# Feed-forward stage: the row scaling moves to the head of GpSimd's step, and four engines take a step's work in another order

### Which function is being tuned?

```python
h = shift_token(x)
q, k, v = split(h @ wqkv)                 # to 8 heads
q = q / clip(norm(q), 1e-12) * qs         # l2norm, the same for k
q, k = rotary_xpos(q, k)
o = local_attention(q, k, v)              # softmax over the own and the preceding window
x = x + o @ wo
h = layernorm(shift_token(x))
a, g = split(h @ w1 + b1)
x = x + (a * gelu(g)) @ w2 + b2
```

### What was edited?

Of the feed-forward block: GpSimd scales f_p first in the step, with the small per-sequence work after it, and f_rot, f_rn and f_qk last; the four refining operations behind each power are gone, the output of the power is used as it is; the power for the layer norm moves from the end of step m = 3 to the next step m = 0. VectorE turns the heads ahead of its copy of the transposed probabilities, takes the maximum with a constant tile in place of a tensor_scalar, and inverts the sums before it adds to y. ScalarE copies f_v and does the first four exponentials ahead of its copy of f_pT, and moves f_oT after f_qT and f_kT. TensorE projects v before the transposes of the probabilities, transposes q and k before it mixes values, does the first two chunks of the MLP's up projection after the mixing, then the scores, then joins the heads. Of attention A: the output projection is taken in round 1 instead of 2, and its addition to x in round 2 instead of 3.

```diff
@@ attention A, TensorE
-                if lt == 2 and done >= 2:
+                if lt == 1 and done >= 2:
                     out_project(s - 2, True)
@@ attention A, VectorE
-                if lt == 3 and done >= 2:
+                if lt == 2 and done >= 2:
                     add_to_x(s - 2)
@@ feed-forward, GpSimd
-        def power_root(out, v, n, done, count):
...
         def step(m, a, b, s2, c, ln, mlp, nxt):
+            if c is not None:
+                pool.wait_ge(f_inverted, upto(c.g))
+                tt(f_p[:, c.par, :, :], f_p[:, c.par, :, :],
+                   f_rsum[:, c.par, :].unsqueeze(2).broadcast_to([P, HF, P]), ALU.mult).then_inc(f_p_ready, 1)
+            if m == 0 and mlp is not None:
+                pool.wait_ge(f_lv_ready, upto_b(mlp.g))
+                pool.wait_ge(f_hn_ready, upto_b(mlp.g - 1, LT))
+                tt(f_rstd[:, :], f_lv[:, :], f_power[:, 0:LT], ALU.pow).then_inc(f_rstd_ready, 1)
...
                 tt(f_rot[:, :], f_rc[:, :], f_rs[:, :], ALU.add).then_inc(f_rotated, 1)
                 pool.wait_ge(f_ss_ready, upto(a.g))
-                power_root([f_rn[:, n, :] for n in range(4)], f_ss[:, 1, :], 16, f_rn_step, upto(a.g - 1, 5))
-                pool.wait_ge(f_rn_step, upto(a.g, 5))
+                tt(f_rn[:, :], f_ss[:, 1, :], f_power[:, :], ALU.pow).then_inc(f_rn_ready, 1)
...
-            if s2 is not None:
-                pool.wait_ge(f_inverted, upto(s2.g))
-                tt(f_p[:, s2.par, :, :], f_p[:, s2.par, :, :],
...
@@ feed-forward, TensorE
                 project_qk(a, b, s2, h)
+                project_v(a, h)
             if c is not None:
                 transpose_probs(m, c, mlp)
-            if a is not None:
-                project_v(a, h)
+            if b is not None:
+                transpose_qk(a, b)
             if c is not None:
                 mix_values(m, c, mlp)
+            if m == 1 and mlp is not None:
...
+                mlp_up(mlp, 1, f_gate_full, (0, 1))
+            if m == 2 and mlp is not None:
...
+                mlp_up(mlp, 0, f_value_full, (0, 1))
+            if m == 3 and nxt is not None:
+                turn_x(nxt)
             if b is not None:
-                transpose_qk(a, b)
+                scores(b)
             if c is not None:
                 join_heads(a, c)
...
             if m == 1 and mlp is not None:
-                mlp_up(mlp, 1, f_gate_full)
+                mlp_up(mlp, 1, f_gate_full, (2,))
...
@@ feed-forward, ScalarE: f_pT copy behind f_v and exps(s2, 0); f_oT copy behind f_qT and f_kT
@@ feed-forward, VectorE
-            ts(f_ss[:, 1, :], f_ss[:, 0, :], L2_EPS, None, ALU.max).then_inc(f_ss_ready, 1)
+            tt(f_ss[:, 1, :], f_ss[:, 0, :], f_eps[:, :], ALU.max).then_inc(f_ss_ready, 1)
...
             if s2 is not None:
                 mask_and_min(s2)
+            if a is not None:
+                turn_heads(a)
             if c is not None:
                 dve.wait_ge(f_pv, upto(c.g - 1))
                 dve.wait_ge(f_pT_full[0], upto(c.g))
...
+            if a is not None:
+                sum_squares(a)
             if m == 0 and mlp is not None:
                 normalize(mlp)
-            if a is not None:
-                turn_heads(a)
-                sum_squares(a)
```

More of the change, by code:

```diff
@@ L547, in program @@
     f_power = sb("f_power", [P, 16])
+    f_eps = sb("f_eps", [P, 16])
     f_xin = sb("f_xin", [P, LT, DIM])
@@ L551, in program @@
     f_ss = sb("f_ss", [P, 2, 16])
-    f_rn = sb("f_rn", [P, 4, 16])
+    f_rn = sb("f_rn", [P, 16])
     f_rc = sb("f_rc", [P, 2 * INNER])
@@ L571, in program @@
     f_lv = sb("f_lv", [P, LT])
-    f_rstd = sb("f_rstd", [P, 4, LT])
+    f_rstd = sb("f_rstd", [P, LT])
     f_hn = sb("f_hn", [P, LT, DIM])
@@ L597, in program @@
     F_CONST = 4
-    F_ZEROS = 5
+    F_ZEROS = 6
     f_qk_full, f_squared, f_turned = tile_sem("f_qk_full"), tile_sem("f_squared"), tile_sem("f_turned", 3)
-    f_summed, f_ss_ready, f_rn_step = tile_sem("f_summed"), tile_sem("f_ss_ready"), tile_sem("f_rn_step", 5)
+    f_summed, f_ss_ready, f_rn_ready = tile_sem("f_summed"), tile_sem("f_ss_ready"), tile_sem("f_rn_ready")
     f_rotated, f_normed = tile_sem("f_rotated"), tile_sem("f_normed")
@@ L613, in program @@
     f_h_left, f_shift_loaded = batch_sem("f_h_left"), starting("f_shift_loaded", 32)
-    f_stats, f_lv_ready, f_rstd_step = batch_sem("f_stats", 2 * LT), batch_sem("f_lv_ready"), batch_sem("f_rstd_step", 5)
+    f_stats, f_lv_ready, f_rstd_ready = batch_sem("f_stats", 2 * LT), batch_sem("f_lv_ready"), batch_sem("f_rstd_ready")
     f_hn_ready, f_hnT_full, f_hnT_moved = batch_sem("f_hn_ready", LT), batch_sem("f_hnT_full"), batch_sem("f_hnT_moved")
@@ L714, in pool_ffn @@
         for n, buf in enumerate((f_hT[DIM // 2:P, 0:1], f_kT[:, :, 0:WINDOW], f_vb[:, :, :], f_h[0:1, 0, DIM // 2:DIM],
-                                 f_power[:, :])):
-            nc.gpsimd.memset(buf, -0.5 if n == 4 else 0.0).then_inc(f_zeros, 1)
+                                 f_power[:, :], f_eps[:, :])):
+            nc.gpsimd.memset(buf, (0.0, 0.0, 0.0, 0.0, -0.5, L2_EPS)[n]).then_inc(f_zeros, 1)
             pool.wait_ge(f_zeros, F_ZEROS * call + n + 1)
@@ L748, in step @@
         def step(m, a, b, s2, c, ln, mlp, nxt):
+            if c is not None:
[6 more added lines that the diff above has]
+                tt(f_rstd[:, :], f_lv[:, :], f_power[:, 0:LT], ALU.pow).then_inc(f_rstd_ready, 1)
+                hold(pool, f_shift_loaded, 32 * (mlp.g + 2))
+                hold(pool, f_h_left, upto_b(mlp.g))
+                rows = y[:, bass.ts(mlp.y, LT), :]
+                tt(rows, rows, f_b2[:, mlp.layer, :].unsqueeze(1).broadcast_to([P, LT, DIM]), ALU.add).then_inc(f_y_biased, 1)
+            if m == 2 and nxt is not None:
+                fetch(nxt)
             if m == 3 and ln is not None:
@@ L757, in step @@
                 pool.wait_ge(f_ss_ready, upto(a.g))
-                power_root([f_rn[:, n, :] for n in range(4)], f_ss[:, 1, :], 16, f_rn_step, upto(a.g - 1, 5))
-                pool.wait_ge(f_rn_step, upto(a.g, 5))
+                tt(f_rn[:, :], f_ss[:, 1, :], f_power[:, :], ALU.pow).then_inc(f_rn_ready, 1)
+                pool.wait_ge(f_rn_ready, upto(a.g))
                 pool.wait_ge(f_rotated, upto(a.g))
@@ L762, in step @@
                 tt(f_qk[:, :].rearrange("p (h d) -> p h d", d=DF), f_rot[:, :].rearrange("p (h d) -> p h d", d=DF),
-                   f_rn[:, 1, :].unsqueeze(2).broadcast_to([P, 16, DF]), ALU.mult).then_inc(f_normed, 1)
-            if s2 is not None:
-                pool.wait_ge(f_inverted, upto(s2.g))
-                tt(f_p[:, s2.par, :, :], f_p[:, s2.par, :, :],
[L767 to L778, removed]
+                   f_rn[:, :].unsqueeze(2).broadcast_to([P, 16, DF]), ALU.mult).then_inc(f_normed, 1)
         ffn_loop(pool, call, step)
@@ L871, in turn_normed, with mlp_up @@
             last.then_inc(f_hnT_full, 1)
-        def mlp_up(mlp, half, full):
-            for n, (at, w) in enumerate(CHUNKS):
+        def mlp_up(mlp, half, full, chunks):
+            for n in chunks:
+                at, w = CHUNKS[n]
                 mm(ps[0:w, PROBS + n, :], f_w1[:, mlp.layer, half * HID + at:half * HID + at + w], f_hnT[:, :],
@@ L903, in step @@
                 project_qk(a, b, s2, h)
+                project_v(a, h)
             if c is not None:
                 transpose_probs(m, c, mlp)
-            if a is not None:
-                project_v(a, h)
+            if b is not None:
+                transpose_qk(a, b)
             if c is not None:
                 mix_values(m, c, mlp)
+            if m == 1 and mlp is not None:
+                pe.wait_ge(f_hid_ready, upto_b(mlp.g - 1, 3))
+                pe.wait_ge(f_hnT_moved, upto_b(mlp.g))
+                mlp_up(mlp, 1, f_gate_full, (0, 1))
+            if m == 2 and mlp is not None:
+                pe.wait_ge(f_gelued, upto_b(mlp.g, 3))
+                mlp_up(mlp, 0, f_value_full, (0, 1))
+            if m == 3 and nxt is not None:
+                turn_x(nxt)
             if b is not None:
-                transpose_qk(a, b)
+                scores(b)
             if c is not None:
@@ L916, in step @@
             if m == 1 and mlp is not None:
-                pe.wait_ge(f_hid_ready, upto_b(mlp.g - 1, 3))
-                pe.wait_ge(f_hnT_moved, upto_b(mlp.g))
-                mlp_up(mlp, 1, f_gate_full)
+                mlp_up(mlp, 1, f_gate_full, (2,))
             if m == 2 and mlp is not None:
-                pe.wait_ge(f_gelued, upto_b(mlp.g, 3))
-                mlp_up(mlp, 0, f_value_full)
+                mlp_up(mlp, 0, f_value_full, (2,))
             if m == 3 and mlp is not None:
                 mlp_down(mlp)
[L925 to L928, removed]
         pe.wait_ge(f_zeros, F_ZEROS * (call + 1))
@@ L960, in step @@
                                      ACT.Square).then_inc(f_squared, 1)
[L961 to L964, removed]
             if a is not None:
```

(35 more changed lines are left out.)

### What does the profiler show before the change?

How to read it: one execution, slowest core, us unless ns; L and a number is a source line. 1 busy time by engine, 2 the same in 40 slices (tenths; PEclk the granted TensorE clock), 3 DMA queues, 4 the chain that set the end, 5 groups by cost and what they waited for, 6 DMA issues and landing times.

```text
span 5373.8 us, 103098 instructions
## 1 busy us (share of the span) xinstructions
PE 4059.5 (76%) x31924; PEld 2448.2 (46%) x31924; DVE 2944.3 (55%) x5889; ACT 2609.7 (49%) x6422; POOL 1836.0 (34%) x2053
## 2 busy tenths in 40 slices
PE   2999999995677777744666665999999547777776
PEld 1444444442445454422222222777777424545554
DVE  2555555554566666642444443666666646666664
ACT  1555555552455555513333333666666325555553
POOL 0000000001777777714222221111111157777774
PEclk9999999997899999965555555999999768999998
DMA  3222222221000000005999999777777210000001
GB/s 116 81 72 75 79 72 75 78 75 50 20 21 20 20 21 20 21 24 193 380 383 379 383 381 362 256 251 259 264 263 254 82 43 21 20 20 21 20 20 26
DMA packets 373727, 701.06 MB, mean 130 GB/s; under 512 B 53220, under 2 KB 160056, under 8 KB 373608
## 3 DMA queue, kind: packets, MB, share of 16 engines
q1 hardware_dynamic: 329576, 565.25, 30.8%
q0 software_dynamic: 44032, 134.30, 6.8%
HBM read 336.53 MB, written 314.64 MB: 121 GB/s over the span
## 4 chain that ended last, share of the span: by engine, by line
PE 40%; POOL 17%; issue 16%; DMA 12%; DVE 10%; POOLq 1%; ACT 1%; SPq 1%; DVEq 1%; ACTq 0%
DMA rel_k<-b_stage_k 11%; POOL f_rn L728 7%; PE ps L332 5%; PE ps L1461 5%; PE ps L1470 4%; PE ps L340 4%; PE ps L351 4%; PE ps L1452 3%; POOL f_rot L756 3%; PE ps L1481 2%; POOL f_p L766 2%; PE ps L1353 1%; DVE b_stage_k L1377 1%; DVE f_ss L1036 1%; PE ps L377 1%
## 5 line engine op out<-in xcount | busy, mean ns | idle before, releaser
L1377 DVE COPY b_stage_k<-ps 128x640 f32<-128x640 f32 (+2 forms) x512 | 359.0, 722 | 470.1 <-DMA rel_k<-b_stage_k 411.1
L430 ACT ACTIVATE a_p<-a_s,a_min 128x512 f32<-128x512 f32 x512 | 365.8, 715 | 471.4 <-DVE a_min L474 471.4
L1374 ACT ACTIVATE b_stage_q<-ps 128x640 f32<-128x640 f32 (+2 forms) x512 | 316.0, 624 | 505.9 <-PE ps L1356 389.0
L474 DVE CUSTOM_DVE_ANT_0 a_s<-ps,a_table 128x512 f32<-128x512 f32 x512 | 333.3, 688 | 409.6 <-PE ps L332 405.4
L1535 ACT ACTIVATE c_p<-c_s,c_min 128x512 f32<-128x512 f32 x512 | 370.2, 723 | 289.9 <-PE ps L1470 178.4
L1353 PE MATMUL ps<-b_e,b_st_k 48*128 48x512 bf16 (+1 forms) x512 | 305.9, 597 | 261.8 <-DVE b_stage_k L1377 261.8
L188 POOL COPY y<-ln_rows 128x512 f32 x32 | 19.9, 622 | 1361.5 <-DVE ln_rows L180 1361.5
L1570 DVE CUSTOM_DVE_ANT_0 c_s<-ps,c_rq 128x512 f32<-128x512 f32 x512 | 352.9, 689 | 202.5 <-PE ps L1461 187.6
L756 POOL TENSOR_TENSOR f_rot<-f_rc,f_rs 128x1024 f32<-128x1024 f32 x128 | 302.4, 2362 | 436.9 <-DVE f_rs L1027 436.6
L817 PE MATMUL ps<-ident,f_p 128*128 128x128 f32 x1024 | 171.0, 321 | 317.5 <-POOL f_p L766 314.3
L952 ACT ACTIVATE f_p<-f_s,f_min 128x128 f32<-128x128 f32 x1024 | 396.1, 393 | 0.3
(11 more groups left out here) (178 smaller groups left out, 9780.4 us busy)
## 6 DMA issues: line engine op xcount, KB each, us to landing
rel_q<-b_stage_q SPq DMA_DIRECT2D x64, 1280.0 KB, 7.8
rel_k<-b_stage_k SPq DMA_DIRECT2D x64, 1280.0 KB, 7.7
c_rq<-rel_q SPq DMA_DIRECT2D x64, 1024.0 KB, 7.4
c_rk<-rel_k POOLq DMA_DIRECT2D x64, 1024.0 KB, 11.8
a_table<-skew_bias SPq DMA_DIRECT2D x64, 896.0 KB, 4.6
f_vb<-f_v SPq DMA_DIRECT2D x256, 128.0 KB, 2.3
rel_k<-b_stage_k SPq DMA_DIRECT2D x32, 1024.0 KB, 9.4
rel_q<-b_stage_q SPq DMA_DIRECT2D x32, 1024.0 KB, 5.3
```

Source lines behind the costliest of these rows:

```text
L430: nc.scalar.activation(a_p[:, lt % 2, h, :], a_s[:, lt % 2, h, :], ACT.Exp, bias=a_min[:, lt % 2, h:h + 1], scale=-1.0, accum_out=a_sum[:, ...
L1377: moves_b1(dve, 1, lambda out, src: nc.vector.tensor_copy(out, src))
```

### How fast was the old version?

| What | Value |
|---|---|
| median of 3 runs | 5377.23 us |
| profiled execution | 5375.44 us, span 5373.8 us |
| PE busy | 4059.5 us (76% of the span) |
| DVE busy | 2944.3 us (55%) |
| ACT busy | 2609.7 us (49%) |
| POOL busy | 1836.0 us (34%) |
| chain that ended last | PE 40%, POOL 17%, issue 16%, DMA 12%, DVE 10% |
| PE idle before the transposes of f_p (L817) | 317.5 us, of which 314.3 us ended by POOL's f_p |

### What was predicted before the run?

The prediction took a dependence loop through GpSimd, TensorE and VectorE to set the feed-forward step, with no engine full. From 5377 us it took 275 us for the shorter step and 25 us for attention A: 5077 us, range 4965 to 5190 us.

### Faster or slower?

Change in run time: -6.3%.

The changed kernel takes 5037.55 us (median of 4 runs, 5036.4 to 5039.37) against 5376.0 us for the kernel before (median of 4, 5370.95 to 5378.79). The ratio is 0.9372, with a 95% interval of 0.9355 to 0.9388.

What follows compares the result with a forecast made beforehand.

Steps and rivals of the forecast that it cites:

- step of 13.0 us: Feed-forward blocks: the step was put at 13.0 us instead of 15.15, 2.15 us x 128 = 275 us less.
- The loop through f_p sets the step, and the change cuts it: Feed-forward blocks: a loop over GpSimd, TensorE and VectorE sets the 15.15 us step; cutting it was to save 275 us.
- GpSimd scales f_p last; the change scales it first: Feed-forward step: f_p, three steps back, would be scaled while TensorE still projects; no separate size given.
- The refinement lies on GpSimd's chain, about 1.3 us a step: Feed-forward step: four refining operations at about 0.22 us each plus gaps, estimated at 1.3 us on GpSimd's chain.
- TensorE needs 10.6 us of a step: Feed-forward blocks: TensorE's work per step, from 491.52 busy us in 700 us, put at 10.6 us.
- TensorE becomes first and keeps a wait of about 2 us before the transposes of q and k: Feed-forward step after the change: TensorE replaces GpSimd as first, waiting about 2 us for VectorE's turning to read the banks.
- The granted clock should rise, within the range: Feed-forward blocks: the granted clock of 0.88 should rise with shorter pauses; no separate saving, covered by the range.
- About 25 us in attention A: Attention A: earlier addition to x removes most of a 29.1 us wait of the next projection, about 25 us less.
- The way to end slower, f_p holding f_rot back: Feed-forward step: f_p awaits late exponentials and delays f_rot; step about 15.6 us, kernel about 5430 us; chance of slower 0.05.

### Why was the prediction right, and where it was off?

The main cause: in the feed-forward blocks a loop of dependences set the step at 15.15 us, while no engine was full. GpSimd scaled f_p, TensorE transposed it, VectorE copied the transposes and only then turned the heads of the next tile, GpSimd added the rotation, took the power, refined it, scaled q and k, and came to f_p again. The change makes this loop shorter (no refinement) and opens it (VectorE turns the heads before the copy). Either of the two alone, in the kernel before, is worth nearly the same: without the refinement it took 5197.45 us, 180.0 us less; with VectorE's order alone 5210.47 us, 167.0 us less.

The two do not add up. With both of them, with attention A's change, and with TensorE and ScalarE in their old order, the kernel took 5117.7 us, 259.8 us less than before; 56.0 of these belong to attention A, so the two cuts together, with the small changes on VectorE and GpSimd, give about 204 us where the single runs would sum to 347. Behind the loop stands TensorE's sequence. In that run it waits 1.9 us in each step for a copy that comes later than it did; the new order of TensorE and ScalarE puts other work there and is worth the last 80.2 us (5117.7 to 5037.55 us). Most of that wait only moves: TensorE then stops 1.8 us before the transposes of q and k, and its idle time falls from 2.8 to 2.4 us a step. The prediction had no term of its own for that order; its step of 13.0 us took it for granted.

Shorter waits are not the whole saving. TensorE's matmuls themselves took less time, at a granted clock of 0.95 instead of 0.91 over 500 us in the middle of the block: 10.4 us of work a step instead of 11.2. Over the whole first block TensorE is busy 747.5 us instead of 794.7, about a third of the 144.6 us by which that block became shorter. The clock rose when the waits became shorter; no run held it fixed, so what the shorter waits alone would have given is not shown.

Point by point:

- **The loop through f_p sets the step, and the change cuts it.** Right. It was forecast to bring the step to 13.0 us and 275 us in all; the step is 12.82 us, and the difference of 338.5 us in the medians less the 56.0 of attention A leaves 282.5. That the step came so close is in part luck, as the points on TensorE and on the clock below say.
- **GpSimd scales f_p last; the change scales it first.** This picture failed as a reason. The traces show GpSimd's long operations in the same succession before and after, f_qk, f_p, f_rot; the last operation of a step's list has become the first of the next. What cut the loop was VectorE's order: with that alone, and GpSimd's order as before, the kernel took 5210.47 us instead of 5377.43.
- **The refinement lies on GpSimd's chain, about 1.3 us a step.** Right for the kernel before: 180.0 / 128 = 1.41 us. In the new order it costs less: put back into the changed kernel it adds 56.9 us, 0.44 us a step, because GpSimd's pause before f_rot takes in the rest. So what an operation is worth depended on what else had been changed.
- **TensorE needs 10.6 us of a step.** Too small for the kernel before: the sum put TensorE's busy share of 1300 to 2000 us, a stretch with the start of the block in it, on the step of 15.15 us measured from 1400 to 1900 us, where TensorE was busy 370.56 us for 33 tiles, 11.2 us each. That 10.4 us were measured after the change goes with the higher granted clock.
- **TensorE becomes first and keeps a wait of about 2 us before the transposes of q and k.** Right in the order: TensorE's share of the chain that ended last rises from 40% to 60%, and that wait is 1.8 us a step. But it is not kept from before, where it was 0.8 us (25.3 us over 33 steps): it is the new order of TensorE and ScalarE that puts it there, for with their old order in the changed kernel TensorE waits 1.9 us before the mixing and not at all before these transposes. The wait is sensitive: with the copy put back ahead of the turning in the changed kernel it grows to 3.0 us, and the kernel takes 5224.6 us. So with VectorE's order undone the rest of the change is slower than the kernel before with the refinement alone left out.
- **The granted clock should rise, within the range.** It rose, from 0.91 to 0.95 of full speed over 500 us in the middle of the first block, as TensorE's busy share went from 74% to 82%. The forecast gave it no term; 0.8 us a step less of busy TensorE went with it, which made good the 0.6 us by which the 10.6 us was too small.
- **About 25 us in attention A.** The mechanism was right and the term too small. Of TensorE's idle time before the projection of q only the 29.1 us put down to the addition was counted; a further 22.9 us, put down to issue, belonged to the same wait, in other instances of the same instruction, and went with it. With the change in attention A alone the kernel took 5321.56 us, 56.0 us less. This is most of the 39 us by which the forecast (5077 us) missed.
- **The way to end slower, f_p holding f_rot back.** It did not come about: f_p waits for the inverse row sums 0.5 us in 39 tiles. Its price was not summed to the end either: 0.45 us a step more makes 5377 + 58 us, and less the 25 us of attention A that is 5410 us and not 5430.

What stays open: GpSimd's small per-sequence operations, and on VectorE the new maximum, the earlier inverse sums and the earlier statistics of the layer norm, which the change moves ahead of them, were not tried by themselves. TensorE's order was not separated from ScalarE's, nor the new place of the MLP's matmuls from the rest of TensorE's order.

### What carries over to other kernels?

When no engine is full, write one step of the timeline down as a chain and look for the operation that comes round again; what lies on it counts in full, and an engine's pause on it is not room to spare (here 3.5 us a step before f_rot took in nothing of the 1.41 us). Two cuts of one loop are not worth their sum: the second is paid only down to the next limit, here TensorE's sequence, and an order that suits the new limit has to come with it. Take a busy time and a step from the same stretch, and one without the start of the block. In a list of what ended idle times, add "issue" to a named wait of the same instruction when both appear and disappear together.

### What did the runs show of the hardware?

A small VectorE instruction is held up while GpSimd's f_rot runs, in both of its forms. Before, the maximum with the constant was a tensor_scalar on 128x16 elements, 175 ns at least but 1243 ns in the median; the change makes it a tensor_tensor with a constant tile, 175 ns at least and 650 ns in the median. In the changed kernel's timeline (start us, duration us) VectorE's instruction ends with GpSimd's:

```profile
1441.88 1.21 DVE L1022 TENSOR_REDUCE f_ss<-f_sq 128x16 f32<-128x1024 f32 x1
1443.19 0.65 DVE L1026 TENSOR_TENSOR f_ss<-f_ss,f_eps 128x16 f32<-128x16 f32 x1
```

```profile
1441.45 2.36 POOL L757 TENSOR_TENSOR f_rot<-f_rc,f_rs 128x1024 f32<-128x1024 f32 x1 [2.81 <-DVE f_rs L1017]
```

```profile
L1036 DVE TENSOR_SCALAR f_ss<-f_ss 128x16 f32<-128x16 f32 x36 | 20.9, 579 | 3.8
```

The Trainium skill, page "SBUF — State Buffer", section "Who interferes with whom", says that a VectorE instruction with two inputs in SBUF contends with a GpSimd instruction that reads SBUF and that the later one is blocked until the other is done, while tensor_reduce does not contend on this chip; for the new form, which has two inputs, and for the reduction the trace agrees, with the times above.

GpSimd's power is dear for its size: 2.92 us for 128x16 elements, against 1.90 us for the scaling of 128x1024. The Trainium skill, page "Perfetto Trace Analysis", section "GPSIMD Engine Instruction", warns that reported spans of GpSimd are unreliable and advises the spacing of starts; here the two agree closely (the power starts at 1443.92 us and f_qk at 1446.91, 2.99 us later; f_p follows f_qk by 1.86 us).
